# Two row scatters under way instead of three in the second expert layer of a four-block kernel

## Chip, cores and metric

One core of one Trainium2 chip. The metric is the device time of one execution in microseconds, taken over several runs. Engines go by the names of the profile: PE (TensorE), DVE (VectorE), ACT (ScalarE), POOL (GpSimd), SP (SyncE).

## What is computed

The activations `x` are 4 batches of 512 tokens of 128 features, all in float32. Eight layers follow one another, each adding to `x` what it makes of the normalised `x`: cross-attention (layers 0, 2, 4, 6) and feed-forward layers (1, 3, 5, 7). Layers 1 and 3 choose experts for each token. The one that matters here is layer 3, 16 experts with the best 3 of them per token:

```python
raw_gate = softmax(einsum('btd,de->bte', x, gate))
_, topk_idx = top_k(raw_gate, 3)
gate_topk = mask * raw_gate / sum          # mask: one where an expert is among the 3
hidden = relu(einsum('btd,edh->bteh', x, W1) + b1)
expert_out = einsum('bteh,ehd->bted', hidden, W2) + b2
out = einsum('bte,bted->btd', gate_topk, expert_out)
```

## The kernel before, in words

The 2048 tokens are 16 tiles of 128 rows, 4 per batch. In layer 3 each row is written to three places in a buffer in device memory, `outbuf`, one place for each of its experts, so that the rows of one expert lie together. This is done by 48 indirect DMAs of POOL, 128 rows of 512 bytes each: `scatter(l, b, parts)` (L640), called by batch and half batch, three scatters for each row tile. They are numbered n = 0 to 47 in the order of issue, n = 12 b + 3 w + k.

Each call begins with two waits, for the batch's places (`s_slot`, L642) and for its normalised rows (`s_xn`, L643). Then, from the fourth scatter on, scatter n waits until scatter n - PLACED has landed (L649), where PLACED is 3; scatter n counts on semaphore n % PLACED, and `placed(n)` (L385) gives the semaphore and the count that tell of it. Where an instruction has several waits, all but one stand in the trace as separate wait instructions ahead of it, under the line of the wait (L649 at the first scatter of a call).

POOL issues in this order: for each batch b the first six scatters, the `power` of the next batch (L627: three small operations that give the factors of a normalisation), the other six; in the last batch there is no `power` between the two calls. After the scatters come 20 stores of result tiles (`tile_stores`, L656), then the 48 gathers that bring each token's three results back (`gather`, L665, `UNDER_WAY[3]` = 3 under way), then small operations for layer 4. Layer 1 has 16 scatters without a limit and 16 gathers with two under way.

The normalised rows are made by ACT (L1683) from what `power` gave; ACT's other work stands in its own order behind them.

The experts are then worked off in 63 tiles of 128 rows ("slots"). SP loads them (`tile_load`, L553) and stores results 0 to 7 and 28 on (`tile_store`, L556). Ahead of tile 0 it waits for the scatters of batches 0 to 2, ahead of tile 12 (EARLY[3]) for the second half of the slot list, which it reads into registers (L541), and for the scatters of batch 3 (`scattered`, L545, waits at L551). Tiles are loaded up to eight ahead. PE turns a tile (L2294), multiplies it by the expert's first weights (L2302) and, for the tile two before, by the second weights (L2315); tile s is turned while tiles s - 1 and s - 2 are multiplied. DVE adds the bias (L1338).

```python
for s in range(SLOT_TILES[l] + PLACES):
    if s == 0:
        scattered(l, 2)
    elif s == EARLY[l]:
        ...
        at.update(tiles_of(l, s, min(SLOT_TILES[l], s + AHEAD + 1)))
        scattered(l, 3)
```

Of the kernel before, what the change touches and what calls it, by code (L numbers as in the profile page):

```python
# [47 lines left out]
PRIOR = {1: (11, 15, 19, 23), 3: (27, 39, 51, 63)}  # L48
SHARE = range(8, 28)
UNDER_WAY = {1: 2, 3: 3}  # L50
PLACED = 3
EARLY = {1: 4, 3: 12}
AHEAD = 31
FROM = {1: 3, 3: 6}
# [14 lines left out]
def build(nc, A, out):  # L69
    ctx = ExitStack()  # L70
    with ctx:
# [255 lines left out]
        def tile_of(buf, i, n=P):  # L327
            return buf[:, i * n:(i + 1) * n]
# [56 lines left out]
        def placed(n):  # L385

            return s_scat[n % PLACED], 16 * (W + n // PLACED + 1)

# [6 lines left out]
        def last_of(l, b):  # L395

            return (b + 1) * W * TOPK[l] - 1
# [39 lines left out]
        def _(sp):  # L437
# [107 lines left out]
            def scattered(l, b):  # L545
# [3 lines left out]
                else:  # L549
                    for i in range(PLACED):  # L550
                        sp.wait_ge(*placed(last_of(3, b) - i))  # L551
# [57 lines left out]
        def _(pool):  # L609
# [30 lines left out]
            def scatter(l, b, parts=range(W)):  # L640
# [3 lines left out]
                for w in parts:  # L644
                    for k in range(TOPK[l]):
                        t = b * W + w
                        n = t * TOPK[l] + k
                        if l == 3 and n >= PLACED:
                            pool.wait_ge(*placed(n - PLACED))  # L649
                        i = nc.gpsimd.indirect_dma_start(rows_of[l][0:MOE[l][0] * REGION * P], bass.IndirectOffsetOnAxis(slots[:, k * T + t:k * T + t + 1], 0), tile_of(xn_all, t), None)  # L650
                        if l == 1:
                            i.then_inc(s_scat[b], 16)
                        else:
                            i.then_inc(s_scat[n % PLACED], 16)

# [1966 lines left out]
```

## Time and profile before

| | |
|---|---|
| median of 3 runs | 504.15 us (503.3, 504.15, 508.56) |
| the profiled execution | 505.78 us |
| its span, first to last instruction | 504.1 us |
| mean granted TensorE clock | 0.851 |
| PE, DVE, ACT, POOL busy | 81%, 66%, 47%, 46% of the span |
| DMA | 55.42 MB, mean 110 GB/s |

All times inside the execution are microseconds from the start of the span. "Idle before" is the time that an engine did nothing ahead of an instruction, with what ended it; "issue" is time in which the engine waited for nothing that the profile shows. The landing of a DMA is counted from the start of its issuing instruction.

### The profile page before, as it was taken

Reading aid. Unit: us, or ns where it says so; the run is one execution under the profiler, and the core shown is the slowest. Engines: PE = TensorE matmul, PEld = TensorE weight load, DVE = VectorE, ACT = ScalarE, POOL = GpSimd, SP = SyncE. Lnnn points to the kernel's source line nnn. Section 1 sums busy time; section 2 is a strip of 40 time slices with the busy share of each in tenths; the row PEclk is TensorE's granted clock in tenths of the full one; section 3 lists DMA queues with packets and bytes.
Section 4 is the critical chain, followed back from the end, with each engine's and each line's share of the span. In section 5 each row is a group of like instructions: output and inputs, shape, how many; then the busy total and the mean of one; then the engine's idle time right before and its main releaser. Section 6 shows DMA issues by size and latency. Waiting matters only on the chain.

```text
span 504.1 us, 10006 instructions
## 1 busy us (share of the span) xinstructions
PE 406.9 (81%) x2628; PEld 338.5 (67%) x2628; DVE 331.9 (66%) x1138; ACT 238.3 (47%) x635; POOL 230.7 (46%) x292
## 2 busy tenths in 40 slices
PE   5688856999888988979999985688999899944350
PEld 4567746988666777839999983466866677833240
DVE  6856543565687765634555676689766678678887
ACT  2431403566445443136767764366557466542231
POOL 3611770003651577773347776776113355351213
PEclk9895557899999985558999999899999999985555
DMA  7899853789249111132445542110000000000003
GB/s 209 244 394 408 283 123 93 272 283 309 70 123 317 31 49 47 43 94 84 124 122 158 158 124 62 53 28 1 0 2 1 0 1 1 1 1 1 0 1 83
DMA packets 60548, 55.42 MB, mean 110 GB/s; under 512 B 11922, under 2 KB 46446, under 8 KB 60366
## 3 DMA queue, kind: packets, MB, share of 16 engines
q1 hardware_dynamic: 53214, 43.64, 27.1%
q0 software_dynamic: 4736, 9.71, 6.6%
q10 hardware_dynamic: 2544, 1.44, 0.9%
q8 instruction: 23, 0.38, 0.3%
q14 instruction: 31, 0.25, 0.2%
HBM read 24.10 MB, written 30.67 MB: 109 GB/s over the span
## 4 chain that ended last, share of the span: by engine, by line
PE 37%; DVE 18%; SPq 15%; POOL 9%; issue 8%; ACT 5%; DVEq 4%; DMA 4%; ACTq 0%; POOLq 0%
SPq L439 14%; PE bank L2302 7%; PE bank L2315 7%; PE bank L2156 4%; PE bank L2172 3%; PE bank L2161 2%; POOL wall L677 2%; PE bank L2294 2%; PE bank L2187 2%; DVE stats L848 2%; ACT xn L1683 2%; DVE e_sb L1258 2%; POOL h_sb L677 1%; POOL rstd L631 1%; PE bank L2445 1%
## 5 line engine op out<-in xcount | busy, mean ns | idle before, releaser
L1777 ACT ACTIVATE r<-bank,b 128x128 f32<-128x128 f32 x218 | 65.8, 365 | 35.3 <-PE bank L2302 34.7
L631 POOL TENSOR_TENSOR rstd<-veps,mhalf 128x4 f32<-128x4 f32 x32 | 33.7, 1054 | 93.0 <-DVE veps L853 92.6
L2315 PE MATMUL bank<-wall,r 128*128 x436 | 67.2, 286 | 1.8 <-DVE h_sb L1338 1.5
L677 POOL DMA_INDIRECT vZ<-outbuf,slots x40 | 39.7, 993 | 58.4 <-DMA outbuf<-h_sb 41.5
L2315 PEld LDWEIGHTS bank<-wall,r 128*128 128x128 f32 x436 | 56.7, 195 | 4.3 <-issue 2.9
L650 POOL DMA_INDIRECT outbuf<-h_sb,slots x48 | 46.7, 973 | 22.9 <-issue 13.8
L2302 PE MATMUL bank<-on,e_sb 128*128 128x128 f32 x348 | 57.0, 294 | 0.2 <-issue 0.2
L2172 PE MATMUL bank<-vB,eT 128*128 128x36 f32 x384 | 49.1, 276 | 0.0
L2172 PEld LDWEIGHTS bank<-vB,eT 128*128 128x128 f32 x384 | 48.9, 200 | 0.0
L2302 PEld LDWEIGHTS bank<-on,e_sb 128*128 128x128 f32 x348 | 47.3, 201 | 0.8 <-issue 0.8
L1344 DVE COPY e_sb<-wall 128x256 f32 (+1 forms) x75 | 24.5, 329 | 33.1 <-PE bank L2302 23.8
L1707 ACT COPY eT<-bank 128x512 f32<-128x512 f32 x48 | 28.0, 582 | 35.2 <-PE bank L2161 35.0
L1338 DVE TENSOR_TENSOR h_sb<-bank,b2all 128x128 f32<-128x128 f32 x86 | 24.9, 290 | 25.2 <-PE bank L2315 23.6
L2156 PE MATMUL bank<-aB,xnT_all 128*128 128x512 f32 x64 | 35.3, 639 | 4.5 <-DVE e_sb L1258 4.5
L2161 PEld LDWEIGHTS bank<-ident,e_sb 128*128 128x128 f32 x192 | 24.0, 146 | 21.8 <-ACT e_sb L1703 10.2
L1769 ACT COPY on<-bank 128x128 f32<-128x128 f32 x86 | 22.9, 267 | 29.6 <-PE bank L2294 27.3
L2294 PE MATMUL bank<-ident,h_sb 128*128 128x128 f32 x86 | 25.9, 303 | 11.9 <-DMA h_sb<-rowbuf 7.4
L2161 PE MATMUL bank<-ident,e_sb 128*128 128x128 f32 x192 | 30.3, 282 | 3.3 <-ACT e_sb L1703 2.0
L848 DVE BATCH_NORM_STATS2 stats<-x 128x6 f32<-128x128 f32 x128 | 28.0, 281 | 4.4 <-POOL x L692 1.5
L1703 ACT ACTIVATE e_sb<-e_sb 128x512 f32<-128x512 f32 x32 | 20.2, 630 | 14.8 <-DVE e_sb L1258 12.4
L2156 PE MATMUL bank<-VW,xnT_all 128*128 128x512 f32 x32 | 18.5, 665 | 10.4 <-DVE e_sb L1258 10.3
L1683 ACT ACTIVATE xn<-x,nmr,rstd 128x128 f32<-128x128 f32 x48 | 19.7, 482 | 12.6 <-POOL nmr L638 12.6
(309 smaller groups left out, 856.7 us busy)
## 6 DMA issues: line engine op xcount, KB each, us to landing
outbuf<-zero SPq DMA_DIRECT2D x17, 1024.0 KB, 12.5
wall<-in_w SPq DMA_DIRECT2D x4, 2048.0 KB, 13.6
outbuf<-h_sb SPq DMA_DIRECT2D x66, 64.0 KB
h_sb<-outbuf SPq DMA_DIRECT2D x63, 64.0 KB
h_sb<-rowbuf SPq DMA_DIRECT2D x23, 64.0 KB
outbuf<-h_sb POOLq DMA_DIRECT2D x20, 64.0 KB, 2.1
x<-in_x ACTq DMA_DIRECT2D x4, 256.0 KB, 5.7
b2all<-in_L_ffn_b SPq DMA_DIRECT2D x1, 1024.0 KB, 15.8
```

The source lines that it names most:

```text
L439: sp.dma_start(dst, src).then_inc(s, 16)
L631: r = nc.gpsimd.tensor_tensor(rstd[:, at], veps[:, at], mhalf[:, 0:W], ALU.pow)
L650: i = nc.gpsimd.indirect_dma_start(rows_of[l][0:MOE[l][0] * REGION * P], bass.IndirectOffsetOnAxis(slots[:, k * T + t:k * T + t + 1], 0), ...
L677: nc.gpsimd.indirect_dma_start(tile_of(yg[l][b], w * K + k), None, outbuf[0:MOE[l][0] * REGION * P], bass.IndirectOffsetOnAxis(slots[:, c: ...
L848: v.bn_stats(stats[:, w * 6:w * 6 + 6], src(w))
L1777: i = a.activation(hT[:, u * 512 + c * P:u * 512 + (c + 1) * P], bank[2 + u][:, c * P:(c + 1) * P], ACT.Relu, bias=b1[l][:, bass.ds(e * C ...
L2156: mm(s_ps[t % 2][:, :], tile_of(xnT_all, t), aB[l][:, (t // W) * 512:(t // W + 1) * 512], start=True, stop=True).then_inc(s_s, 1)
L2161: i = nc.tensor.transpose(tile_of(e_ps[t % 2], c), e_sb[:, (t % 2) * 512 + c * P:(t % 2) * 512 + (c + 1) * P], ident[:, :])
L2172: i = mm(o_ps[p % 2][:, at + c * VC:at + (c + 1) * VC], eT[:, (t % 2) * 512 + c * P:(t % 2) * 512 + (c + 1) * P], vB[l][:, ((t // W) * 4 + ...
L2294: nc.tensor.transpose(bank[4 + s % 2][:, 0:P], tile_of(xs, s % PLACES), ident[:, :]).then_inc(s_xt, 1)
L2302: h = mm(tile_of(bank[2 + s % 2], c), tile_of(w1s[l][s % RING], c), tile_of(xsT, s % 2), start=True, stop=True)
L2315: y = mm(bank[6 + s % 2][:, 0:P], hT[:, (s % 2) * 512 + c * P:(s % 2) * 512 + (c + 1) * P], wall[:, bass.ds(e * n + (WHALF + c * P), P)], ...
```

## The change

The number of layer 3's scatters that may be under way, PLACED, goes from 3 to 2. Scatter n waits for scatter n - 2 and counts on semaphore n % 2; `scattered(3, b)` on SP waits for the last two scatters of the batch, on two semaphores in place of three. UNDER_WAY, the limit of the gathers, stays as it is.

```diff
 UNDER_WAY = {1: 2, 3: 3}
-PLACED = 3
+PLACED = 2
 EARLY = {1: 4, 3: 12}
```

## Rows read from the trace of the kernel before

**Rows 1.** The page: shares of the chain that ended last by line, and the scatters' group
```profile
SPq L439 14%; PE bank L2302 7%; PE bank L2315 7%; PE bank L2156 4%; PE bank L2172 3%; PE bank L2161 2%; POOL wall L677 2%; PE bank L2294 2%; PE bank L2187 2%; DVE stats L848 2%; ACT xn L1683 2%; DVE e_sb L1258 2%; POOL h_sb L677 1%; POOL rstd L631 1%; PE bank L2445 1%
...
L650 POOL DMA_INDIRECT outbuf<-h_sb,slots x48 | 46.7, 973 | 22.9 <-issue 13.8
```

**Rows 2.** Chain that ended last, 224 to 263 us: start, length, what
```profile
224.43 1.07 issue
225.49 0.66 PE bank L2294 x2
...
262.49 1.80 DMA outbuf<-h_sb
```

**Rows 3.** Waits of engine PE, 226 to 264 us: total, times, longest
```profile
PE bank L2302 <- issue: 0.2, 1, 0.2
```

**Rows 4.** Timeline of POOL: start, length, instruction, idle before and its releaser
```profile
166.77 1.08 POOL L650 DMA_INDIRECT outbuf<-h_sb,slots  x1 [7.89 <-DVE slots L1074]
...
181.47 0.96 POOL L650 DMA_INDIRECT outbuf<-h_sb,slots  x1 [0.30 <-issue]
...
183.99 0.96 POOL L650 DMA_INDIRECT outbuf<-h_sb,slots  x1 [0.30 <-issue]
...
217.15 0.96 POOL L650 DMA_INDIRECT outbuf<-h_sb,slots  x1 [0.30 <-DMA outbuf<-h_sb,slots]
...
232.30 0.96 POOL L650 DMA_INDIRECT outbuf<-h_sb,slots  x1 [0.30 <-issue]
241.24 0.60 POOL L663 DMA_DIRECT2D outbuf<-h_sb  x1 [7.99 <-DVE h_sb L1338]
```

**Rows 5.** Line 650, 182.6 to 219 us: landing times that the view tells
```profile
DMA to landing us min/median/max: 2.2/2.2/2.5
```

**Rows 6.** Line 650, 219.7 to 233 us: the same
```profile
DMA to landing us min/median/max: 2.2/2.4/3.7
```

**Rows 7.** Chain that ended last, 264 to 275 us
```profile
264.31 0.04 POOLq L670
264.35 0.77 issue
...
274.05 0.26 issue
274.31 1.04 POOL h_sb L677
```

**Rows 8.** Timeline of SP, 219 to 262 us
```profile
219.57 6.87 SPq L554 DMA_DIRECT2D h_sb<-outbuf  x9
...
237.87 0.33 SPq L554 DMA_DIRECT2D h_sb<-outbuf  x1
...
243.06 18.15 SPq L554 DMA_DIRECT2D h_sb<-outbuf  x21
```

**Rows 9.** Line 541 on SP, 235 to 238 us: duration min/median/max, start
```profile
L541 SPq TENSOR_LOAD <-at_list x1: 1954/1954/1954, 235.6 to 235.6; - x1
```

**Rows 10.** Line 551 on SP, 237 to 238 us: the same
```profile
L551 SPq EVENT_SEMAPHORE  x1: 17/17/17, 237.6 to 237.6; - x1
```

**Rows 11.** Timeline of PE, 240 to 246 us
```profile
241.00 0.30 PE L2294 MATMUL bank<-ident,h_sb 128*128 128x128 f32 x1
...
245.76 0.30 PE L2294 MATMUL bank<-ident,h_sb 128*128 128x128 f32 x1
```

**Rows 12.** Chain that ended last, the first tile load of layer 1
```profile
85.18 1.74 DMA h_sb<-rowbuf
```

**Rows 13.** Timeline of POOL, gathers of layer 1, two under way
```profile
132.52 1.01 POOL L677 DMA_INDIRECT vZ<-outbuf,slots  x1 [0.19 <-issue]
...
135.35 0.95 POOL L677 DMA_INDIRECT vZ<-outbuf,slots  x1 [0.56 <-DMA vZ<-outbuf,slots]
```

**Rows 14.** Timeline of ACT, 210 to 218 us
```profile
210.21 1.65 ACT L1683 ACTIVATE h_sb<-x,nmr,rstd 128x128 f32<-128x128 f32 x4 [3.66 <-POOL nmr L638]
217.59 2.05 ACT L1755 COPY VW<-bank 128x512 f32<-128x512 f32 x4 [5.73 <-PE bank L2265]
```

## The prediction

> **What bounds the kernel now.** I read the page first. In its chain that ended last the scatters' line, L650, has no share, though the group keeps POOL busy for 46.7 us [rows 1]; so the scatters cost nothing by themselves, and the question is who needs them and by when. The chain itself, followed through the stretch, runs over PE: PE's last wait is an issue gap ahead of the first tile's turn at 225.49, and from there it goes over PE's matmuls to the store at 262.49 with which the gathers can begin [rows 2]. The view of the waits agrees: from 226 to 264 us PE waits 0.2 us in all [rows 3]. The reader is to see that in this stretch PE sets the pace and that the tiles' loads are always there in time. A delay of the scatters counts from the moment at which a load is not.
>
> The timeline of POOL shows the scatters back to back from 166.77 to 232.30, 0.30 us between one and the next, and "issue" as the reason [rows 4]: the limit of three doesn't bind. Two scatters' starts lie 2.52 us apart (181.47 and 183.99 are numbers 10 and 12), thus one takes 1.26. POOL then has 8 us of idle time until its first store at 241.24 [rows 4].
>
> **What one wait for the scatter before last costs.** Three terms.
>
> The ordinary scatter. A scatter lands 2.2 us after its start [rows 5]. How long an operation that waits for a landing takes to start after it is seen at a gather: 0.26 us [rows 7]. 2.2 + 0.26 = 2.46, and POOL comes to scatter n only 2.52 us after scatter n - 2. The margin is 0.06 us, with rounding of the landing 0.01 to 0.11: the ordinary scatter loses nothing, since POOL's own work on the scatter between covers the wait. It is a thin cover: where a landing takes more than 2.26, the rest is lost, and as nothing on POOL is idle it is never made up until 233.
>
> The first scatter of a call. There the wait stands as an instruction of its own ahead of the scatter (L649), and the scatter begins only after it. The trace has such a pair at the first gather: the wait takes 0.04, then 0.77 pass until the gather starts [rows 7]. So the scatter starts 2.2 + 0.04 + 0.77 = 3.01 us after the one before last, not 2.52: 0.49 lost. There are seven calls after the first. In three of them a power stands ahead (n = 6, 18, 30), and its operations hide the landing; four are left, n = 12, 24, 36 and 42: 4 x 0.49 = 2.0 us. From below this is 0 (if the 0.77 was something of the gather's own), from above 4 x 0.8. I take 2.0, as it is the only pair in the rows.
>
> Late landings. Up to 219 us the longest landing that the view tells is 2.5 [rows 5]: 2.5 + 0.26 - 2.52 = 0.24 lost, and as the view tells of about a third of the scatters, some three of these: 0.7. In the last batch SP's tile loads are under way too, and the median is 2.4, the longest 3.7 [rows 6]. At 2.4 each step of two scatters takes 2.66 in place of 2.52; ten scatters, n = 38 to 47, are five steps: 0.7. From below both are 0, from above, with every landing at 2.5 from the start, 23 steps x 0.24 = 5.5.
>
> A rule of the Trainium skill can be set beside these rows (DMA: Bandwidth & Descriptors, Anatomy of one DMA — SWDGE (gpsimd) path): a DMA issued by GpSimd takes some 2.0 us that don't change, and its bytes at 436 GB/s. For 64 KB that is an estimate of 2.15, for every scatter alike; no landing would then be late and the sum would be the 2.0 us of the calls alone. The last batch, with a median of 2.4 and 3.7 at most, shows that it doesn't hold beside the loads.
>
> Sum on POOL: the last scatter starts 2.0 + 0.7 + 0.7 = 3.4 us later, at 235.7, and lands at 235.7 + 2.4 = 238.1.
>
> **Who stands behind the scatters.** On POOL: the powers of batches 2 and 3, later by 0.5 to 1.7 us. ACT's rows of batch 3 wait for the latter (3.66 idle); they start at 210.21 and take 1.65, and ACT's next work waits for PE until 217.59: 5.7 us of room [rows 14]. POOL's stores have the 8 us before 241.24. Neither is late.
>
> On SP, tile 0. Its wait is for the scatters of batches 0 to 2; the last of them starts at 217.15 [rows 4], now 1.7 later (two calls, 1.0, and the 0.7 of late landings). The first load goes from 219.57 [rows 8] to 221.3. A tile load of the same 64 KB, where the chain has one, takes 1.74 [rows 12]: there at 223.0, and PE turns it at 225.49 [rows 2], whose gap before is not the load's. 2.5 us to spare.
>
> On SP, tile 12. Today SP reads the second half of the list from 235.6 on, for 1.95 us [rows 9], and finds the scatters landed: its wait at 237.6 takes 17 ns [rows 10]. The load goes out at 237.87 [rows 8], 0.27 later. With the last landing at 238.1 SP waits 0.5, and load 12 and all that follow on SP are 0.5 later; there SP has no idle time until some twenty loads later (21 in 18.15 us, 0.86 each [rows 8]).
>
> Does PE feel it? Tile 12 is turned at 241.00, 3.13 after its load goes out, tile 16 at 245.76, 2.70 after 243.06 [rows 8, 11]. With 1.74 for the load [rows 12] this leaves 1.4 and 1.0, and 0.5 is hidden. But loads share the DMA engines with POOL's stores from 241 on, and a 64 KB transfer of this kernel takes as long as 3.7 [rows 6]: then nothing is left. I take the cautious end, all 0.5, because what is measured in a crowded stretch stands nearer to these loads than the lone load of layer 1. Everything after PE's stretch (last store, gathers, layer 4) moves with it.
>
> **The sum.** The profiled execution took 505.78, its span 504.1; the rest lies outside the span and doesn't change. 505.78 + 0.5 = 506.3. This execution stands 1.6 above the median of the runs, 504.15; on that footing the forecast is 504.15 + 0.5 = 504.65, rounded 504.7. A measurement of this kernel can tell about 1%, 5 us, from no change; this is none. A gain isn't seen anywhere: what the change removes, one wait on SP (17 ns) and the chance of a third scatter under way, is not on the chain.
>
> **The rivals.**
>
> Nothing binds at all: the limit of two is kept by the scatters' own pace, only the calls cost, and the last landing is at 232.30 + 2.0 + 2.2 = 236.5, before SP asks at 237.6. The time is 504.15. For it: two steps of pace, 2.52, exceed 2.46, and today's last landing, 232.30 + 3.7 = 236.0 at the latest, was before SP too. Against it: the median of 2.4 in the last batch. The constant cost of the Trainium skill's page would lead here. What tells this case from the forecast is SP's wait alone.
>
> Stragglers: one landing of 3.7 at the very end, as one of today's, and twice the late landings, 2.0 + 2 x 1.4 = 4.8 on POOL. Last landing 232.30 + 4.8 + 3.7 = 240.8, load 12 at 241.1, 3.2 late; with 0 to 1.4 of room PE loses 1.8 to 3.2: 506.0 to 507.4, still within 1%.
>
> Every scatter pays, and the kernel is slower: a wait for the one before last ends late each time, as in layer 1, where gathers with two under way go 2.83 us per two (132.52 to 135.35), 0.56 idle before the second [rows 13]. 0.31 x 23 steps = 7.1, with the calls 9.1; the last landing comes at 232.30 + 9.1 + 2.4 = 243.8, load 12 at 244.1, 6.2 late, less 1.0 of room: 5.2, and 509.4. It decides from 1%, 5 us, that is from a landing of about 2.55 for the average scatter on. Against it: gathers land later than scatters, whose median is 2.2 with nothing beside them [rows 5].
>
> **How the numbers follow.** Forecast (0 to 1.5 late) 0.45; nothing binds 0.33; stragglers 0.12; every scatter pays 0.08; a gain through a cause that I don't see 0.02. Only the fourth is above 1%, only the last could be below -1%: faster 0.02, same 0.90, slower 0.08. The range begins at the lowest run before less a little, 503.0 (nothing binds), and goes to 508.0: stragglers, 507.4, and 0.6 for the spread of the runs. Left out are most of the slow rival and the gain, and a tenth of the rest.
>
> **What would show it.** In the profile of the changed kernel: scatters at 1.26 in most places; a gap of about 0.8 in place of 0.30 ahead of n = 12, 24, 36 and 42, "DMA" as releaser; the last scatter at 235 to 237; SP's wait at L551 for batch 3 no longer 17 ns but about half a microsecond; PE waiting at most that long in tiles 12 to 18; the gathers at their old pace. The mechanism is wrong if scatters go at 1.4 throughout, if there is no gap at the calls, or if PE waits at its first tile. The time is wrong if PE's loss between 226 and 264 exceeds 3 us or if the difference comes up elsewhere than there.

## The result, and the profile after

The changed kernel takes 509.26 us (median of 16 runs, 507.49 to 513.64), the kernel before, in the same rounds, 505.04 (16 runs, 500.92 to 508.81): a ratio of 1.010, with a 95% interval of 1.007 to 1.013. By the ratio that is 5 us slower; the medians differ by 4.2. The forecast was no change that can be measured, 504.7, and its range ended at 508.0. Of the 4.6 between forecast and measurement 0.9 is the footing, a median before of 504.15 in three runs and of 505.04 in sixteen; the rest, 3.7, is what the change cost beyond the 0.5 that was forecast for it. The profiled execution of after took 509.24, its span 507.5, 3.4 over the one of before.

The page of after, its span, two lines of the chain that ended last, and two groups:

```profile
span 507.5 us, 10004 instructions
...
PE 38%; DVE 17%; DMA 13%; POOL 11%; issue 8%; ACT 5%; DVEq 4%; SPq 3%; POOLq 0%; ACTq 0%
DMA outbuf<-h_sb,slots 9%; PE bank L2315 8%; PE bank L2302 8%; PE bank L2156 3%; POOL outbuf L650 3%; PE bank L2294 2%; PE bank L2011 2%; PE bank L2172 2%; POOL rstd L631 2%; ACT xn L1683 2%; PE bank L2161 2%; DVE stats L848 2%; POOL wall L677 2%; DMA b2all<-in_L_xattn_Wv 1%; PE bank L2445 1%
...
L650 POOL DMA_INDIRECT outbuf<-h_sb,slots x48 | 47.3, 985 | 29.0 <-DMA outbuf<-h_sb,slots 15.9
...
L2294 PE MATMUL bank<-ident,h_sb 128*128 128x128 f32 x86 | 26.3, 306 | 13.6 <-DMA h_sb<-outbuf 8.2
```

The landings of the scatters had no share of the chain [rows 1]; now they lead it with 9%, and L650 has 3% more. L650's busy time is 0.6 us longer, its idle time 6.1, with the landings as releaser. PE waits 8.2 us for tile loads.

POOL's timeline, after:

```profile
181.37 0.96 POOL L650 DMA_INDIRECT outbuf<-h_sb,slots  x1 [0.30 <-DMA outbuf<-h_sb,slots]
...
185.00 0.96 POOL L650 DMA_INDIRECT outbuf<-h_sb,slots  x1 [1.42 <-DMA outbuf<-h_sb,slots]
...
202.76 1.41 POOL L650 DMA_INDIRECT outbuf<-h_sb,slots  x1 [0.80 <-DMA outbuf<-h_sb,slots]
204.74 0.96 POOL L650 DMA_INDIRECT outbuf<-h_sb,slots  x1 [0.57 <-DMA outbuf<-h_sb,slots]
...
219.21 1.10 POOL L650 DMA_INDIRECT outbuf<-h_sb,slots  x1 [1.26 <-DMA outbuf<-h_sb,slots]
...
222.35 0.96 POOL L650 DMA_INDIRECT outbuf<-h_sb,slots  x1 [0.78 <-DMA outbuf<-h_sb,slots]
...
231.15 0.96 POOL L650 DMA_INDIRECT outbuf<-h_sb,slots  x1 [1.04 <-DMA outbuf<-h_sb,slots]
...
236.38 0.95 POOL L650 DMA_INDIRECT outbuf<-h_sb,slots  x1 [1.74 <-DMA outbuf<-h_sb,slots]
...
238.90 0.96 POOL L650 DMA_INDIRECT outbuf<-h_sb,slots  x1 [0.31 <-DMA outbuf<-h_sb,slots]
```

Most scatters still stand 0.30 behind the one before (number 10, at 181.37), as in [rows 4]. The first scatters of calls, n = 24 and 36, at 202.76 and 222.35, have 0.80 and 0.78. At n = 12 and 42 (185.00, 231.15) a late landing comes on top. And there are gaps that are no call's: 0.57, 1.26 (n = 34), 1.74 (n = 45), and three of about half a microsecond. The last scatter starts at 238.90, in before at 232.30; the first was at 166.67, in before at 166.77. So it is 6.7 later.

The chain of after shows both kinds of gap, the wait with its 0.72 of issue ahead of n = 42, and the landing of n = 43 that took 3.70:

```profile
230.43 0.72 issue
231.15 0.96 POOL outbuf L650
...
232.41 3.70 DMA outbuf<-h_sb,slots
...
238.90 2.25 DMA outbuf<-h_sb,slots
```

SP's timeline, after:

```profile
223.06 4.56 SPq L554 DMA_DIRECT2D h_sb<-outbuf  x9
...
241.31 0.33 SPq L554 DMA_DIRECT2D h_sb<-outbuf  x1
```

PE's timeline, after, with the idle time ahead:

```profile
224.88 1.08 PE L2294 MATMUL bank<-ident,h_sb 128*128 128x128 f32 x2 [4.91 <-DMA h_sb<-outbuf]
...
243.21 0.33 PE L2294 MATMUL bank<-ident,h_sb 128*128 128x128 f32 x1 [2.34 <-DMA h_sb<-outbuf]
...
250.49 0.33 PE L2294 MATMUL bank<-ident,h_sb 128*128 128x128 f32 x1 [0.93 <-DMA h_sb<-outbuf]
```

Tile 0 is loaded 3.5 later than in [rows 8], tile 12 3.44 later. PE has idle time ahead of its first tile in every execution (3.15 in before, for "issue", with the turn of [rows 2]); here it is 4.91 and ends with the load: 1.8 lost. Ahead of tile 12 it idles 2.34 and of tile 17 0.93. Together 5.1 us, the size of the measured loss. (This pair of profiles differs by only 3.5 at the first gather, which starts at 268.60 against 265.12. Without the 1.8 PE would have come to tile 0 at 223.1 in after, 2.4 ahead of before, so 2.7 would be expected; 0.8 I don't account for.)

### The profile page after: what moved, and what is told of

Same layout as the page of the kernel before. It is cut to its first block, busy times and chain, and to the rows that moved or that the text cites. A ratio compares the mean times of both kernels' runs of the same rounds, so it can differ in the third digit from the quotient of the medians.

```text
span 507.5 us, 10004 instructions
## 1 busy us (share of the span) xinstructions
PE 413.8 (82%) x2628; PEld 344.0 (68%) x2628; DVE 331.9 (65%) x1138; ACT 238.5 (47%) x635; POOL 231.1 (46%) x292
## 4 chain that ended last, share of the span: by engine, by line
PE 38%; DVE 17%; DMA 13%; POOL 11%; issue 8%; ACT 5%; DVEq 4%; SPq 3%; POOLq 0%; ACTq 0%
DMA outbuf<-h_sb,slots 9%; PE bank L2315 8%; PE bank L2302 8%; PE bank L2156 3%; POOL outbuf L650 3%; PE bank L2294 2%; PE bank L2011 2%; PE bank L2172 2%; POOL rstd L631 2%; ACT xn L1683 2%; PE bank L2161 2%; DVE stats L848 2%; POOL wall L677 2%; DMA b2all<-in_L_xattn_Wv 1%; PE bank L2445 1%
## 5 line engine op out<-in xcount | busy, mean ns | idle before, releaser
L677 POOL DMA_INDIRECT vZ<-outbuf,slots x40 | 39.6, 989 | 54.9 <-DMA outbuf<-h_sb 39.8
L650 POOL DMA_INDIRECT outbuf<-h_sb,slots x48 | 47.3, 985 | 29.0 <-DMA outbuf<-h_sb,slots 15.9
L2172 PEld LDWEIGHTS bank<-vB,eT 128*128 128x128 f32 x384 | 50.6, 206 | 0.0
L2172 PE MATMUL bank<-vB,eT 128*128 128x36 f32 x384 | 50.6, 281 | 0.0
L2294 PE MATMUL bank<-ident,h_sb 128*128 128x128 f32 x86 | 26.3, 306 | 13.6 <-DMA h_sb<-outbuf 8.2
L2161 PE MATMUL bank<-ident,e_sb 128*128 128x128 f32 x192 | 31.4, 289 | 3.3 <-ACT e_sb L1703 2.0
L2294 PEld LDWEIGHTS bank<-ident,h_sb 128*128 128x128 f32 x86 | 12.6, 146 | 21.4 <-DMA h_sb<-outbuf 11.5
L2156 PE MATMUL bank<-VW,xnT_all 128*128 128x512 f32 x32 | 20.3, 725 | 6.9 <-DVE e_sb L1258 6.8
```

The lines of the kernel that those rows point to most:

```text
L677: nc.gpsimd.indirect_dma_start(tile_of(yg[l][b], w * K + k), None, outbuf[0:MOE[l][0] * REGION * P], bass.IndirectOffsetOnAxis(slots[:, c: ...
L2156: mm(s_ps[t % 2][:, :], tile_of(xnT_all, t), aB[l][:, (t // W) * 512:(t // W + 1) * 512], start=True, stop=True).then_inc(s_s, 1)
L2161: i = nc.tensor.transpose(tile_of(e_ps[t % 2], c), e_sb[:, (t % 2) * 512 + c * P:(t % 2) * 512 + (c + 1) * P], ident[:, :])
L2172: i = mm(o_ps[p % 2][:, at + c * VC:at + (c + 1) * VC], eT[:, (t % 2) * 512 + c * P:(t % 2) * 512 + (c + 1) * P], vB[l][:, ((t // W) * 4 + ...
L2294: nc.tensor.transpose(bank[4 + s % 2][:, 0:P], tile_of(xs, s % PLACES), ident[:, :]).then_inc(s_xt, 1)
```

## The experiments

Each has a profile and a ratio to the kernel before, timed in the same rounds. "Stretch" below is the start of the last scatter less that of the first, in us; it is 65.5 in before and 72.2 in after, and what it has over 65.5 is the scatters' lateness. Where an edit adds lines, PE's turn (L2294) and the scatter (L650) stand 1, 3 or 4 lines further down.

**The changed kernel again** (no edit).

> The changed kernel once more, for how much its profile moves from run to run. Theory (late landings and separate waits, added up on POOL until SP's wait ahead of tile 12 feels them): last scatter 5 to 8 us later than the 232.30 of before, SP waits 2 to 5 us at its second wait for scatters, PE waits about as long less 1 at tiles 12 to 18, time 1% above before. Rival (something other than the scatters, such as the granted clock): the last scatter's lateness and the time don't go together.

1.0083 (1.0049 to 1.0117). Stretch 73.1. PE comes to tile 0 with its ordinary gap (3.18) and idles 2.95 at tile 12. Then the granted clock drops, with PE busy throughout (columns: window, its length, busy time and count of PE, PEld, DVE, ACT, POOL, granted clock, DMA share, GB/s):

```profile
238.00:241.80 3.80, 0.85 (x8) 0.67 (x8) 1.04 (x4) 0.71 (x3) 1.17 (x2) 1.00 0.31 90
241.80:245.20 3.40, 3.40 (x19) 3.40 (x18) 0.65 (x3) 1.63 (x7) 0.54 (x1) 0.50 0.39 111
245.20:252.00 6.80, 6.76 (x53) 6.20 (x53) 3.77 (x15) 4.82 (x19) 2.65 (x5) 1.00 0.43 124
```

From tile 12's turn to tile 18's it takes 8.4 us, 7.1 in before: the stall costs 2.95 and 1.3 behind it.

**The kernel before again** (no edit).

> The kernel before once more, for the room of another execution. Theory (the room at tile 12 belonged to one execution, in which the clock was low for 41 us and PE turned its first tile at 225.5, 58.7 us after the first scatter): scatters again 65.5 us from first to last; where PE comes to its first tile sooner, 54 to 56 us after the first scatter as in the run with four, SP asks for the last scatters when they have just landed or before, and the room is under 1 us. Rival (the room is the same each time): SP asks 1.5 us or more after the last landing.

0.9971 (0.9941 to 1.0002): identical code can read 0.3% off. Stretch 65.7. This execution differs from the one that the prediction was built on. From its first scatter (165.45) to PE's first turn (221.99) it takes 56.5 us, in before 58.7 (166.77 to 225.49). The clock differs with it. In before it is at half, 1.2 GHz, from 190 to 231 in one piece (first line, columns as above), here it is full for 3.4 us in between (the other three):

```profile
190.20:231.00 40.80, 36.42 (x173) 28.95 (x174) 19.50 (x90) 11.99 (x30) 31.21 (x35) 0.50 0.20 62
...
190.00:209.60 19.60, 19.15 (x99) 17.12 (x98) 10.89 (x53) 4.74 (x12) 14.98 (x19) 0.50 0.14 44
209.60:213.00 3.40, 2.83 (x30) 2.07 (x28) 3.00 (x12) 0.84 (x3) 2.69 (x3) 1.00 0.12 39
213.00:226.70 13.70, 10.19 (x48) 6.37 (x40) 3.39 (x12) 6.37 (x16) 10.45 (x11) 0.50 0.32 97
```

The other profiles with scatters this early agree. From the first scatter to PE's first turn it takes 58.7, 59.0 and 59.2 us where the clock is at half from 187 or 190 us to that turn, 56.5 here, and 54.9 and 55.2 where it is full for 6.8 us in between. No run sets the clock, so this is an agreement and not an experiment.

SP's own work follows PE's, so it comes to its wait for batch 3 at 233.7, only 2.5 after the last scatter's start (231.17); in before that was 5.3 (232.30 and 237.6) [rows 4, 10]. With 2.2 to 2.4 for a landing nothing is to spare.

**Four under way.**

```diff
-PLACED = 3
+PLACED = 4
```

> Four under way in place of two. Theory: as with three no wait for an earlier scatter is ever late, the last scatter starts at 232 to 233, SP finds the scatters landed, and the time is that of before within 0.5%. Rival (each scatter fewer under way helps or harms the transfers beside it): the time moves on the other way from three to four, faster than before by some 0.5 to 1%, or slower.

1.000 (0.9964 to 1.0037); stretch 65.4, and no scatter has a gap for the limit. So three is enough for POOL. Here PE comes earlier still, 54.9 us after the first scatter. SP's waits from 230 to 236 us (total, times, longest):

```profile
SPq L554 <- DMA outbuf<-h_sb,slots: 1.0, 1, 1.0
```

SP waits 1.0 for batch 3, with scatters as early as before's (load 12 goes out at 234.45). PE doesn't feel it: tile 12 is turned 1.9 after that, at 236.38, without a gap.

**Two in the last batch alone, and two ahead of it alone** (from the kernel before).

```diff
+                        under_way = 2 if n >= 36 else PLACED
-                        if l == 3 and n >= PLACED:
-                            pool.wait_ge(*placed(n - PLACED))
+                        if l == 3 and n >= under_way:
+                            pool.wait_ge(*placed(n - under_way))
```

(The other kernel has `n < 36` there.)

> Two under way in the last batch alone (scatters 36 to 47), three before it. Theory: only the last batch's share of the lateness, 2.5 to 3.5 us at the last scatter; last landing at 237 to 238.5, so SP waits 0 to 1 us and PE loses 0 to 1: time within 0.3% of before. Rival (the last batch, beside the tile loads, carries all of it): last scatter 5 us late or more, time 0.7 to 1% above.

> Two under way in batches 0 to 2 (scatters 2 to 35), three in the last. Theory: last scatter 2.5 to 4 us late, SP waits 0.5 to 2.5, PE loses 0 to 2: time 0 to 0.4% above before. The two halves' lateness add up to that of the changed kernel, their times don't, as each half has the room of about 2 us to itself. Rival (batches 0 to 2 carry all of it): last scatter 6 late, time 1% above.

Late alone: 1.0041 (1.0006 to 1.0076), stretch 68.6; PE's ordinary gap at tile 0 (3.16), 3.34 at tile 12, where 0 to 1 was expected, and half the clock from 239.9 to 246.7. Early alone: 1.0033 (0.9999 to 1.0068), stretch 68.6; PE idles 5.93 at tile 0, 2.8 more than ordinary, 0.16 at tile 12 and 0.68 at tile 13:

```profile
224.48 1.08 PE L2295 MATMUL bank<-ident,h_sb 128*128 128x128 f32 x2 [5.93 <-DMA h_sb<-outbuf]
239.78 0.33 PE L2295 MATMUL bank<-ident,h_sb 128*128 128x128 f32 x1 [0.16 <-DMA h_sb<-outbuf]
241.69 0.33 PE L2295 MATMUL bank<-ident,h_sb 128*128 128x128 f32 x1 [0.68 <-DMA h_sb<-outbuf]
```

The late half delays only the second of SP's waits, and PE pays at tile 12 behind it. The early half delays both; PE pays at tile 0, and as it is then 2.8 later itself, little at tile 12. The two ratios add to 0.7%, most of the whole, each uncertain by 0.35; the prediction's working had no loss at the first wait.

**Lateness without the limit.** Three under way, and three small operations on scratch columns ahead of n = 30 and of n = 42.

```diff
+                        if l == 3 and n in (30, 42):
+                            for j in range(3):
+                                at = slice(W * (j + n), W * (j + n + 1))
+                                nc.gpsimd.tensor_tensor(c7[:, at], ones[:, 0:W], mhalf[:, 0:W], ALU.pow)
```

> Three under way as before, but POOL is given three small operations of 1.05 us each ahead of scatter 30 and three ahead of scatter 42 (they write scratch that nothing reads until it is written anew): the lateness of the changed kernel without its limit. Theory (only the scatters' lateness counts): last scatter 5.5 to 6.5 us later after the first than before, SP's wait and PE's stall as in the changed kernel, time 0.6 to 1% above before. Rival (the limit harms through something else, the pace or the transfers): time of before within 0.3%.

1.0084 (1.0049 to 1.0119); stretch 71.2, 5.7 late. PE's waits from 224 to 244 us (total, times, longest):

```profile
PE bank L2298 <- DMA h_sb<-outbuf: 8.4, 2, 6.0
```

Those are 5.97 at tile 0 and 2.45 at tile 12. The limit isn't needed for the loss: late scatters give it, at the same two places. Little is left for anything else in the change, such as SP's two waits in place of three.

**The separate wait at every scatter.** Two under way, and each scatter repeats the two waits that are already fulfilled, so that its own wait stands apart.

```diff
+                        if l == 3:
+                            pool.wait_ge(s_slot, B + b + 1)
+                            pool.wait_ge(s_xn, rows_no(l, b) + 1)
```

> Two under way, and every scatter repeats the waits for places and rows, so that each has a separate wait ahead of it. Theory: 3.01 us for every two scatters in place of 2.52, 23 steps x 0.49 = 11 more, less the three powers that hide one step each, plus the late landings: last scatter 14 to 17 us late, first tile's load at 230 to 232, PE 5 to 7 late at tile 0 and 10 to 13 at tile 12: time 514 to 518. Rival (a separate wait costs nothing by itself): the time of the changed kernel, 509.

1.0217 (1.0163 to 1.0272), stretch 82.2. POOL's timeline:

```profile
230.64 0.96 POOL L653 DMA_INDIRECT outbuf<-h_sb,slots  x1 [0.31 <-issue]
232.39 0.96 POOL L653 DMA_INDIRECT outbuf<-h_sb,slots  x1 [0.79 <-DMA outbuf<-h_sb,slots]
233.66 0.96 POOL L653 DMA_INDIRECT outbuf<-h_sb,slots  x1 [0.31 <-issue]
```

Nearly every second scatter has about 0.8 in place of 0.30: 0.5 for a separate wait, the price that the prediction took from the gather.

**No separate wait.** Two under way; a batch's two waits stand ahead of a small operation of POOL's own, so that the scatter behind it carries its wait itself; the second call of a batch has none. Run twice, then with four under way.

```diff
-        mhalf = sb("mhalf", 2 * W)
+        mhalf, idle = sb("mhalf", 2 * W), sb("idle", 1)
...
-                pool.wait_ge(s_slot, (b + 1) if l == 1 else B + b + 1)
-                pool.wait_ge(s_xn, rows_no(l, b) + 1)
+                if 0 in parts:
+                    pool.wait_ge(s_slot, (b + 1) if l == 1 else B + b + 1)
+                    pool.wait_ge(s_xn, rows_no(l, b) + 1)
+                    if l == 3:
+                        nc.gpsimd.memset(idle[:, :], 0.0)
```

> Two under way, but the waits for a batch's places and rows are carried by a small operation of POOL of their own ahead of the batch's first scatter (and left out at the second call of a batch, where they are met already), so that no scatter has a separate wait ahead of it. Theory: the four first-of-call losses go, 2.0 us by the rows and up to 2.8 as measured; late landings stay, so the last scatter is 3.5 to 4.5 late, load 12 about 1 to 1.5, time 0.1 to 0.4% above before. Rival (the separate waits carry nearly all): last scatter under 1 us late and the time that of before. Rival (they carry nothing): last scatter 6.6 late and time 1% above.

> Two under way with the waits for places and rows on an operation of their own, once more: the first time gave the time of before within its interval (1.002) but a profile with the last scatter 71.5 us after the first. Theory: the late landings of that execution were more than usual; here 68 to 70 us, and the time 0 to 0.4% above before. Rival (its scatters are as late as the changed kernel's and the time was a draw): 72 us, time 0.8 to 1% above.

> Four under way and no separate waits ahead of scatters: no limit that binds, and the three scatters behind a power start 0.4 us sooner. Theory: 64 to 64.5 us from the first scatter to the last, one less than before; where SP waits for the last landing it gains up to 1 us: time 0 to 0.2% below before, hardly to be told from it. Rival (the separate waits sit in the sequencer's slack and give nothing): 65.5 us and the time of before.

Two: 1.002 (0.9988 to 1.0051) and 1.0012 (0.9978 to 1.0045). Four: 0.9953 (0.9927 to 0.9979), in the rounds in which the kernel before, unchanged, read 0.9971, so no gain that can be told from that; its stretch was 65.1, where 64 to 64.5 was expected. POOL's timeline of the first run of these: the wait is gone from the start of the call (n = 12, behind the small operation), the late landings stay (n = 14):

```profile
184.30 0.11 POOL L646 MEMSET idle<- 128x1 f32 x1
184.60 0.96 POOL L653 DMA_INDIRECT outbuf<-h_sb,slots  x1 [0.19 <-issue]
185.87 0.96 POOL L653 DMA_INDIRECT outbuf<-h_sb,slots  x1 [0.30 <-DMA outbuf<-h_sb,slots]
188.31 0.96 POOL L653 DMA_INDIRECT outbuf<-h_sb,slots  x1 [1.49 <-DMA outbuf<-h_sb,slots]
```

The stretch was 71.5 and 69.2 all the same. That didn't fit: 6.0 late without a loss that can be seen, when 5.7 late gave 0.84% above. In the first of these profiles PE came only 61.1 us after the first scatter, with a low clock, and never waited for a load; but a profile is one execution, the ratio is over many. The control with three under way was missing too.

**The split.** The changed kernel; the edit just shown with two and with three under way; and three under way with two operations of 0.2 us at the four places of the separate waits:

```diff
+                        if l == 3 and n in (12, 24, 36, 42):
+                            for j in range(2):
+                                at = slice(W * (j + n), W * (j + n + 1))
+                                nc.gpsimd.tensor_scalar(c7[:, at], ones[:, 0:W], -1.0, None, ALU.mult)
```

> The kernel after, unchanged, as the mark for the three others of this call. The theory: last scatter 72 to 74 us after the first, tile 12's load late by 3 to 4 us, ratio to before 1.008 to 1.010.

> Limit of two, waits of a batch on an operation of their own, so no separate wait ahead of a scatter; what is left is late landings alone. If late landings carry most of the loss (some 4 of the 6.7 us in the profile), the ratio to before is 1.004 to 1.006. If the four separate waits carry it, it equals the same edit with a limit of three within 0.2%, both at 0.998 to 1.001.

> The same edit with the limit of three, the control for it: last scatter 65 to 65.5 us after the first, no gaps ahead of scatters. If the edit has no effect of its own the ratio is 0.998 to 1.002; the difference between this and the limit of two with the same edit is what late landings cost.

> Limit of three, two small operations (about 0.24 us each) ahead of scatters 12, 24, 36 and 42, the places of the separate waits: about 0.45 us at each, 1.8 in all, last scatter at 67 to 67.5 us after the first. If lateness counts in proportion (5.7 us late gave 0.84%), the ratio is 1.002 to 1.003. If there is room for the first 2 us, it is 0.999 to 1.001.

| | ratio, 95% | stretch |
|---|---|---|
| changed kernel | 1.0088 (1.0058 to 1.0117) | 70.9 |
| no separate wait, two | 1.0024 (0.9988 to 1.0060) | 68.8 |
| no separate wait, three | 0.9994 (0.9966 to 1.0023) | 65.1 |
| delays at the calls, three | 1.0042 (1.0013 to 1.0072) | 67.7 |

The delays at the calls alone, 2.2 late in the profile, cost 0.42%; the late landings alone 0.24 + 0.06 = 0.30%. Neither expectation was met: landings were to give 0.4 to 0.6% or nothing, the delays 0.2 to 0.3% or nothing. Together they make 0.72 of the 0.88%, each uncertain by 0.3 or more, and the 0.30 alone is not clear of nothing. The medians of the first three rows, timed in the same rounds, are 510.0, 507.3 and 504.5 us: 2.8 us lower without the separate waits, and 2.8 lower again without the late landings. The first of these steps is not that of the separate waits alone: the edit also takes the idle 0.54 ahead of the scatter behind each power down to 0.17, 1.1 us in all. As far as this goes, both count, and the separate waits hardly less than the landings, though they make only 2.0 of the 6.7, 7.6 and 5.4 us by which the three profiles of the changed kernel are late. Whether a microsecond of the calls really costs more than one of the landings stays open.

**SP's wait two tiles later**, with two and with three under way, to take SP's wait out of the way of the scatters.

```diff
-EARLY = {1: 4, 3: 12}
+EARLY = {1: 4, 3: 14}
```

> Two under way, but SP asks for batch 3's scatters ahead of tile 14 rather than tile 12 (the early list holds 14 tiles). Theory (PE loses only by that wait): load 14, not load 12, goes out at about 241.3, when PE needs it at 243.4 less 1.8: PE loses 0 to 1 us, time within 0.3% of before, though the last scatter is as late as in the changed kernel. Rival (the loss is made elsewhere): time 1% above before.

> Three under way as before, with the wait for batch 3's scatters ahead of tile 14: the control for the same edit with two. Theory: scatters as before, the time that of before within 0.4%, as nothing waits for them now; a little faster if the tight loads of tiles 16 to 18 gain room. Rival (the early list's length has a cost of its own): slower by 0.5% or more.

1.0069 (1.0030 to 1.0107) with two, 1.0072 (1.0042 to 1.0102) with three. The control, which was to read the time of before, shows that the edit has a cost of its own. The second half of the list, read in 1.95 us in before [rows 9], takes 6.7 and 6.6 (line 541 on SP):

```profile
L541 SPq TENSOR_LOAD <-at_list x1: 6712/6712/6712, 235.1 to 235.1; - x1
```

SP is held up by its own read then, to 241.8 and 242.1, whatever the scatters do, and PE idles 2.6 and 3.3 ahead of a turn near 244. With SP late for another reason, two and three cost the same, which fits a change that acts through SP's waits alone. The read doesn't wait for the list, which DVE had finished at 228.9 and 228.4 (L1136). Why it takes so long there wasn't tried.

## Why the prediction was wrong, point by point

**The ordinary scatter** loses nothing: right. Gaps of 0.30 in most places, by the thin cover of 0.06.

**The first scatter of a call** loses 0.49, four times, 2.0: right in place and size (0.80 and 0.78 where nothing else comes on top). That the 0.77 belongs to the wait and not to the gather, which the lower bound had left open, is shown by the kernel with the wait at each scatter.

**Late landings, 1.4: the step that failed first.** Right in mechanism, mis-sized. Of the 6.7 us 2.0 are the separate waits, so 4.7 are left; 0.6 of that is longer issues on POOL (1.41 at n = 24, 1.10 at n = 34), and the landings made the other 4.1. [Rows 5] gave a longest landing of 2.5 up to 219, but that view told of about a third of the scatters, and those it left out were not like those it told of. The times of the semaphores' steps, which the trace of before also keeps, have n = 7 landing after 3.14 and n = 24 after 3.17, and the view of rows 5 in the profile of the kernel before again, of another third, has 3.1 as the longest from 182 to 219. By the prediction's own sum, 3.1 + 0.26 - 2.52, each of these costs 0.8 to 0.9 with two under way. With three under way a landing of 3 us leaves no gap on POOL, which comes to a scatter only 3.8 us (three times 1.26) after the one that it waits for. With two, each is a gap. In after, n = 10, 23, 32 and 43 landed 2.8 to 3.7 after their start; the start of the scatter that waited gives it back (n = 25 at 204.74, less 0.26 from landing to start, less n = 23's start at 201.00, is 3.5). The upper bound, 5.5, was in the working, and the value was taken near the low end. With 4.7 in place of 1.4 the sum follows through: the last scatter starts 3.2 later than the forecast's 235.7, lands at 241.15, and SP waits 3.5 where 0.5 was forecast (237.7 to 241.2).

**Tile 0, 2.5 to spare: the second step that failed.** The room was read from one execution, in which PE came late, with a half clock from 190 to 231. With scatters just as early PE has come up to 3.8 us sooner after the first scatter (54.9 with four under way, 55.2 with three and no separate wait, 56.5 and 58.7 in the two profiles of the kernel before). The loads of tile 0 were also 3.5 later, not 1.7. PE lost 1.8 there in after, nothing and 1.3 in the two other profiles of the same code (gaps of 3.18 and 4.43). By the prediction's own signs a wait at PE's first tile meant that the mechanism was wrong, and a loss over 3 us from 226 to 264 that the time was; in after both came (1.8 at tile 0, then 2.34 and 0.93).

**Tile 12.** SP's 1.6 of room (237.6 against 236.0) was that execution's too: the same code again left next to none. On the other side the forecast was too cautious: it let nothing be hidden between load and turn, and 1.2 were. Load 12 went out 3.44 later, and its turn came 1.90 after it instead of 3.13 [rows 8, 11], so 2.2 later. Tile 17's 0.93 wasn't in the working, nor the half clock that follows the stall in other profiles.

**The order of the rivals.** "Every scatter pays", the slower one, came out in its number (509.4) by luck, and not in its way: no pitch of 1.4, and most gaps 0.30. It was the stragglers' mechanism. That rival's load 12 at 241.1 is near the measured 241.31, but by two misses that cancel: 6.7 us on POOL for its 4.8, and an ordinary last landing, 2.25, for its 3.7. What it lacked was the loss at tile 0 and at tile 17, so the working had ended it at 507.4. "Nothing binds" fell. That lateness by itself is enough for a loss of this size was shown by the kernel that is late without the limit.

**The constant landing.** By the rule of the Trainium skill that the prediction weighed (DMA: Bandwidth & Descriptors, Anatomy of one DMA — SWDGE (gpsimd) path), all scatters of 64 KB land after an estimated 2.15. The ordinary one agrees, with 2.2; landings of 3.5 and 3.2 at 201 and 216 us, before any tile load was under way, don't.

## What to carry to other kernels

A wait that is free in the trace of before says nothing of the tail of what it waits for: a limit lowered by one exposes each late landing, so price it by the longest landings, and by the upper bound where the view tells of only some. Room behind a late engine is a property of one execution; look for what goes with that engine's time (here its clock) before it is spent. And a wait that stands apart, behind others ahead of the same DMA, costs half a microsecond more than one that the DMA carries itself.

## What the runs showed of the hardware

Landings over 2.8 come at about the same three to four times in most profiles, and there the trace has an instruction load on a DMA queue of its own. The DMA view of after, 201 to 204.6 us, around the landing of n = 23 (queue, kind: packets, MB, share of 16 engines):

```profile
q0 software_dynamic: 64, 0.13, 12.2%
q8 instruction: 1, 0.02, 1.6%
```

One packet at 1.6% of 16 engines over 3.6 us is one engine for 0.9 us, and that landing is 1.3 over the ordinary 2.2. In after all four landings above 2.8 have such a packet beside them (at 182, 202 and 234 us of 0.02 MB, at 217 of 0.01); two more packets, of 0.01 MB at 187 and 229, stand beside landings of 2.4 and 2.65.

A scatter counts its semaphore up in 16 steps, and the trace keeps the time of each. For n = 23, 15 of them came within 2.24 us of the start, and the last after 3.47; for n = 10, 32 and 43 it was 15 by 2.22, 2.22 and 2.28 and the last at 2.84, 3.21 and 3.70. So it is one step of 16 that is late, and not the scatter as a whole. Over all 18 profiles 70 scatters landed after more than 2.8; in 66 of them 15 steps were there by 2.6, and 68 had an instruction packet under way in that time, as against 216 of all 839 scatters whose 16 steps are recorded. That is an agreement in the records, not an experiment: no run took the loads away.

The Trainium skill (DMA: Bandwidth & Descriptors, Why a DMA increments its semaphore by 16 and not by 1) says that up to 16 engines finish a DMA independently and that only the full count means landed; one engine that is held up would then hold up the landing, and the one late step agrees. The Trainium skill (Runtime: NRT & Kernel Launch, Instruction fetch mechanics) says that instructions are fetched in blocks of 16 KiB over a DMA queue and that the cost is mostly hidden. The packets of 0.02 MB agree, those of 0.01 MB are half of that; if the loads are the cause, their cost isn't hidden with two scatters under way.

PE's stall at tile 12 (at tile 14 where SP's wait stands there), 2.0 to 4.0 us, was followed by 3.4 to 6.8 us at half the clock in seven profiles, among them that of the changed kernel again; in two (after, with 2.34, and the third of this code, with 2.11) it wasn't.

The list read of SP (L541) took 2.0 us in after, from 235.6 on, and 6.6 to 6.7 where it stands two tiles later in SP's order, from 235.1 and 235.4 on; so it isn't the time at which it begins.
